# Collecting the output of an expert block in PSUM by identity products

### What does this kernel compute?

```python
x = L0_attn_x                                   # (4, 512, 128)
h = _layernorm(x) * (1 + ca) + sa
x = x + ga * attention(h)                       # x2 in the kernel
h = _layernorm(x) * (1 + cb) + sb
# gb: (4, 1, 128), one row per batch, with |gb| >= 0.25
gate_scores = softmax(h @ gate_w + gate_b)      # 8 experts
top_g, top_i = top_k(gate_scores, 2)
e = relu(h @ w1 + b1) @ w2 + b2                 # every expert, w1 128x512, w2 512x128
return x + gb * sum(top_g[..., None] * take(e, top_i), axis=2)
```

### Which lines change?

The output of each half batch is collected in one PSUM bank, divided by `gb`: the bias product and `x2 / gb`, the latter through a product with the identity matrix, are started after the last expert tile. When a part's picks are there, they are added in the same bank by identity products, one for each pick, or one for both in parts 1, 3 and 5, where VectorE adds the two picks first. One VectorE operation per part multiplies the bank by `gb` on the way to SBUF. During the tiles VectorE computes `1 / gb` once and `x2 / gb` for each batch; GpSimd's part in the mixing is gone.

```diff
@@ -140,6 +140,7 @@
         hotg = ring("hotg", 2, [P, TPB, TOP_K, E])
         dense = [sb(f"dense{b}", [P, TPB, E]) for b in range(B)]
         denseT = sb("denseT", [TPB * E, B, P])
+        inv_gb = sb("inv_gb", [P, B, P])
 
         nt, cend, cst, rel, left, taken = (sb(n, [1, E]) for n in ("nt", "cend", "cst", "rel", "left", "taken"))
         cnt = ring("cnt", len(PLANS), [1, E])
@@ -160,6 +161,7 @@
         y = ring("y", RING, [P, P])
         y01 = [w1_sb[:, 2 * b:2 * b + 2].rearrange("p e h -> p (e h)").rearrange("p (t k d) -> p t k d", t=TPB, k=TOP_K)
                for b in range(B)]
+        out_rows = [x_all[:, b] for b in range(B)]
         rows_dram = nc.dram_tensor("rows_dram", (EMPTY + P, ROW), F32, kind="Internal").ap()
         y_dram = nc.dram_tensor("y_dram", (N * TOP_K, P), F32, kind="Internal").ap()
 
@@ -167,7 +169,10 @@
         BV, BM = bank("BV"), bank("BM")
         FX, FG, FY = BT[0], BQ, [BV, BM]
 
-        b2_banks = BS + BS
+        SUM = [BS[0], BS[1], BT[1], BT[0], BQ[0], BQ[1], BM, BV]
+        ADDED = (1, 3, 5)
 
         def tiles(b):
             return b[:, :].rearrange("p (t d) -> p t d", t=TPB)
@@ -186,9 +191,9 @@
             "e8_in e8_ok picks_ok gate_ok rank_psum place_ok slot_ok copy_ok dest_ok "
             "dense_ok "
 
-            "plan_ok pad_ok gT_psum gT_ok b2_psum b2_step b2_done "
-            "xtT_psum xtT_ok w1_ok h_psum relu_ok out_psum y_ok picks_sum dve_picks mix_ok o_ok pool_o_ok").split()
+            "plan_ok pad_ok gT_psum gT_ok inv_ok base_ok "
+            "xtT_psum xtT_ok w1_ok h_psum relu_ok out_psum y_ok picks_added sum_psum o_ok").split()
         S = {n: sem(n) for n in names}
         x_in = [sem(f"x_in{b}") for b in range(B)]
         w_in, col_in, small_in, wmod_in, pads_in = (sem(n) for n in ("w_in", "col_in", "small_in", "wmod_in", "pads_in"))
@@ -280,11 +285,8 @@
             for c, (b, half) in enumerate(parts):
                 sp.dma_start(y01[b][:, half], y_t[b, :, half]).then_inc(y_in[c], 16)
             for c, (b, half) in enumerate(parts):
-                if c == len(parts) - 2:
-                    sp.wait_ge(S["pool_o_ok"], 1)
-                else:
-                    sp.wait_ge(S["o_ok"], min(c + 1, len(parts) - 1))
-                sp.dma_start(out_t[b, :, half], xn[b][:, half]).then_inc(out_done, 16)
+                sp.wait_ge(S["o_ok"], c + 1)
+                sp.dma_start(out_t[b, :, half], out_rows[b][:, half]).then_inc(out_done, 16)
             sp.wait_ge(out_done, 16 * len(parts))
 
 
@@ -386,16 +388,6 @@
                 pool.wait_ge(S["y_ok"], j + 1)
                 nc.gpsimd.indirect_dma_start(y_dram, bass.IndirectOffsetOnAxis(xt[i][:, DEST:DEST + 1].bitcast(U32), 0), y[i][:], None,
                                              bounds_check=N * TOP_K - 1, oob_is_err=False).then_inc(y_out[i], 16)
-            pool.wait_ge(S["b2_done"], B)
-            for c in range(1, len(parts) - 1):
-                b, half = parts[c]
-                pool.wait_ge(y_in[c], 16)
-                nc.gpsimd.tensor_tensor(xn[b][:, half], y01[b][:, half, 0], y01[b][:, half, 1], ALU.add).then_inc(S["picks_sum"], 1)
-            b, half = parts[-2]
-            pool.wait_ge(S["mix_ok"], len(parts) - 1)
-            nc.gpsimd.tensor_tensor(xn[b][:, half], xn[b][:, half], x2[:, b, half], ALU.add).then_inc(S["pool_o_ok"], 1)
 
 
         @block.scalar
@@ -713,15 +705,33 @@
                     mm = nc.tensor.transpose(BT[1][0:TPB * E, b * P:(b + 1) * P], dense[b][:].rearrange("p t e -> p (t e)"), ident[:])
                 mm.then_inc(S["gT_psum"], 1)
 
-            def expert_biases(b):
-                if b == 0:
+            def start_sum(c):
+                b, half = parts[c]
+                if c == 0:
                     pe.wait_ge(S["gT_ok"], 1)
                     pe.wait_ge(b2_in, 16 * TPB)
-                if b >= 2:
-                    pe.wait_ge(S["b2_step"], b - 1)
-                nc.tensor.matmul(b2_banks[b][:], denseT[:, b], b2_blocks[:].rearrange("g t d -> g (t d)"), start=True,
-                                 stop=True).then_inc(S["b2_psum"], 1)
+                if c == 3:
+                    pe.wait_ge(S["xtT_ok"], TILES)
+                if c >= 6:
+                    pe.wait_ge(S["y_ok"], TILES - 1 + (c - 6))
+                nc.tensor.matmul(SUM[c][:, 0:2 * P], denseT[:, b], b2_blocks[:, half].rearrange("g t d -> g (t d)"),
+                                 start=True, stop=False)
+                pe.wait_ge(S["base_ok"], b + 1)
+                nc.tensor.matmul(SUM[c][:, 0:2 * P], ident[:], x2[:, b, half].rearrange("p t d -> p (t d)"), start=False, stop=False)
+            def sum_picks(c):
+                b, half = parts[c]
+                out_cols = SUM[c][:, 0:2 * P].rearrange("p (t d) -> p t d", t=2)
+                pe.wait_ge(y_in[c], 16)
+                if c in ADDED:
+                    pe.wait_ge(S["picks_added"], ADDED.index(c) + 1)
+                    mm = nc.tensor.matmul(out_cols, ident[:], xn[b][:, half], start=False, stop=True)
+                else:
+                    for k in range(TOP_K):
+                        mm = nc.tensor.matmul(out_cols, ident[:], y01[b][:, half, k], start=False, stop=k == TOP_K - 1)
+                mm.then_inc(S["sum_psum"], 1)
 
             pe.wait_ge(S["silu_ok"], 1)
             for i, n in enumerate((0, 1, 3, 4)):
@@ -820,9 +830,10 @@
                 step(j)
                 if j == 8:
                     gates_transposed()
-                if j in (11, 17):
-                    expert_biases((j - 11) // 3)
-                    expert_biases((j - 11) // 3 + 1)
+            for c in range(len(parts)):
+                start_sum(c)
+            for c in range(len(parts)):
+                sum_picks(c)
 
 
         @block.vector
@@ -1157,43 +1168,30 @@
 
                     dve.wait_ge(S["gT_psum"], 1)
                     nc.vector.tensor_copy(denseT[:].rearrange("g b p -> g (b p)"), BT[1][0:TPB * E, :]).then_inc(S["gT_ok"], 1)
-                if 13 <= j < 21:
-                    b = (j - 13) // 2
-                    if j % 2:
-                        dve.wait_ge(S["b2_psum"], b + 1)
-                        nc.vector.tensor_tensor(xn[b][:], tiles(b2_banks[b]), modB[:, b, GB:GB + 1].broadcast_to([P, TPB, P]),
-                                                ALU.mult).then_inc(S["b2_step"], 1)
-                    else:
-                        dve.wait_ge(S["b2_step"], b + 1)
-                        nc.vector.tensor_tensor(x2[:, b], x2[:, b], xn[b][:], ALU.add).then_inc(S["b2_done"], 1)
+                if j == 12:
+                    nc.vector.reciprocal(inv_gb[:], modB[:, :, GB]).then_inc(S["inv_ok"], 1)
+                if 13 <= j < 13 + B:
+                    b = j - 13
+                    if b == 0:
+                        dve.wait_ge(S["inv_ok"], 1)
+                    nc.vector.tensor_tensor(x2[:, b], x2[:, b], inv_gb[:, b:b + 1].broadcast_to([P, TPB, P]),
+                                            ALU.mult).then_inc(S["base_ok"], 1)
 
             def add_picks(c):
                 b, half = parts[c]
                 dve.wait_ge(y_in[c], 16)
-                nc.vector.tensor_tensor(xn[b][:, half], y01[b][:, half, 0], y01[b][:, half, 1], ALU.add).then_inc(S["dve_picks"], 1)
+                nc.vector.tensor_tensor(xn[b][:, half], y01[b][:, half, 0], y01[b][:, half, 1], ALU.add).then_inc(S["picks_added"], 1)
 
             def finish(c):
                 b, half = parts[c]
-                dve.wait_ge(S["mix_ok"], c + 1)
-                nc.vector.tensor_tensor(xn[b][:, half], xn[b][:, half], x2[:, b, half], ALU.add).then_inc(S["o_ok"], 1)
-            last = len(parts) - 1
-            dve.wait_ge(S["b2_done"], B)
-            add_picks(0)
-            for c, (b, half) in enumerate(parts):
-                if c == last:
-                    add_picks(c)
-                if c in (0, last):
-                    dve.wait_ge(S["dve_picks"], 1 if c == 0 else 2)
-                else:
-                    dve.wait_ge(S["picks_sum"], c)
-                nc.vector.tensor_tensor(xn[b][:, half], xn[b][:, half], modB[:, b, GB:GB + 1].broadcast_to([P, TPB // 2, P]),
-                                        ALU.mult).then_inc(S["mix_ok"], 1)
-                if c and c != last:
-                    finish(c - 1)
-            finish(last)
+                dve.wait_ge(S["sum_psum"], c + 1)
+                nc.vector.tensor_tensor(out_rows[b][:, half], SUM[c][:, 0:2 * P].rearrange("p (t d) -> p t d", t=2),
+                                        modB[:, b, GB:GB + 1].broadcast_to([P, TPB // 2, P]), ALU.mult).then_inc(S["o_ok"], 1)
+            for c in range(len(parts)):
+                if c + 1 in ADDED:
+                    add_picks(c + 1)
+                finish(c)
```

### Where does the old version spend its time?

How to read it: one execution, slowest core, us unless ns; L and a number is a source line. 1 busy time by engine, 2 the same in 40 slices (tenths; PEclk the granted TensorE clock), 3 DMA queues, 4 the chain that set the end, 5 groups by cost and what they waited for, 6 DMA issues and landing times.

```text
span 178.0 us, 3943 instructions
## 1 busy us (share of the span) xinstructions
PE 140.6 (79%) x1034; PEld 118.3 (66%) x1034; DVE 120.5 (68%) x555; ACT 82.6 (46%) x215; POOL 93.1 (52%) x126
## 2 busy tenths in 40 slices
PE   7499999998967854896999999999999999900000
PEld 2344586674857743795999699699999999900000
DVE  6468689597699989399685379587556566503780
ACT  2013764788763622654465266256555666100000
POOL 6230362503878778767777625525545445541730
PEclk9858999999997555599999999999999999975555
DMA  4989900000111013515444322221120000008851
GB/s 121 258 288 354 286 27 19 6 0 2 47 49 60 30 62 80 148 45 129 140 126 119 107 63 61 62 61 49 42 78 28 30 26 33 25 0 248 280 150 29
DMA packets 19830, 16.76 MB, mean 94 GB/s; under 512 B 3727, under 2 KB 16598, under 8 KB 19810
## 3 DMA queue, kind: packets, MB, share of 16 engines
q1 hardware_dynamic: 16434, 11.89, 23.9%
q0 software_dynamic: 2272, 4.24, 7.1%
q10 hardware_dynamic: 1104, 0.40, 0.9%
HBM read 10.64 MB, written 6.33 MB: 95 GB/s over the span
## 4 chain that ended last, share of the span: by engine, by line
PE 58%; POOL 11%; DVE 10%; DMA 9%; issue 6%; SPq 2%; ACT 1%; DVEq 0%; POOLq 0%
PE BQ L690 18%; PE BM L704 9%; POOL rows_dram L365 9%; PE BV L704 9%; DMA xc<-in_L_attn_Wo 3%; PE BT L681 2%; DMA w_sb<-y_dram 2%; PE BS L723 2%; DVE xn L1192 2%; PE BQ L567 2%; DVE xn L1178 2%; PE BS L754 2%; DVE relu L1043 2%; PE BQ L570 1%; DMA rows_dram<-rows,slot 1%
## 5 line engine op out<-in xcount | busy, mean ns | idle before, releaser
L1043 DVE TENSOR_SCALAR relu<-BQ,b_cols 128x128 f32<-128x128 f32 x156 | 43.9, 345 | 26.2 <-PE BQ L690 25.8
L387 POOL DMA_INDIRECT y_dram<-y,xt x39 | 38.3, 982 | 32.0 <-ACT y L467 22.3
L690 PE MATMUL BQ<-xtT,w_now 128*128 128x128 f32 x312 | 43.1, 283 | 0.9 <-ACT xtT L461 0.6
L690 PEld LDWEIGHTS BQ<-xtT,w_now 128*128 128x128 f32 x312 | 39.3, 198 | 2.8 <-issue 2.8
L365 POOL DMA_INDIRECT rows_dram<-rows,slot x32 | 32.0, 999 | 16.6 <-issue 8.8
L457 ACT ACTIVATE w_now<-w_sb 128x512 f32 x39 | 24.4, 628 | 8.7 <-issue 8.7
L461 ACT ACTIVATE xtT<-BT 128x128 f32<-128x128 f32 x39 | 10.8, 277 | 25.9 <-PE BT L681 25.9
L704 PE MATMUL BV<-w_sb,relu 128*128 x160 | 21.3, 276 | 0.3 <-DVE relu L1043 0.2
L704 PE MATMUL BM<-w_sb,relu 128*128 x152 | 20.2, 276 | 1.1 <-DVE relu L1043 1.1
L704 PEld LDWEIGHTS BV<-w_sb,relu 128*128 128x128 f32 x160 | 19.4, 192 | 0.8 <-issue 0.8
L704 PEld LDWEIGHTS BM<-w_sb,relu 128*128 128x128 f32 x152 | 18.5, 192 | 1.3 <-issue 1.3
(11 more groups left out here) (194 smaller groups left out, 234.5 us busy)
## 6 DMA issues: line engine op xcount, KB each, us to landing
xt<-rows_dram SPq DMA_DIRECT2D x39, 65.0 KB, 1.9
w_sb<-in_L_ffn_w SPq DMA_DIRECT2D x1, 2048.0 KB, 10.7
w_sb<-y_dram SPq DMA_DIRECT2D x8, 256.0 KB, 5.1
x_all<-in_L_attn_x SPq DMA_DIRECT2D x4, 256.0 KB, 5.5
out_x<-xn SPq DMA_DIRECT2D x8, 128.0 KB, 1.8
y_dram<-y,xt POOLq DMA_INDIRECT x39, 2.3
rows_dram<-pad_rows SPq DMA_DIRECT2D x9, 65.0 KB
rows_dram<-rows,slot POOLq DMA_INDIRECT x32, 2.4
```

Of the source, the lines that this page charges most:

```text
L387: nc.gpsimd.indirect_dma_start(y_dram, bass.IndirectOffsetOnAxis(xt[i][:, DEST:DEST + 1].bitcast(U32), 0), y[i][:], None, bounds_check=N * ...
L690: mm = nc.tensor.matmul(FG[u][:, k * P:(k + 1) * P], w1_now[u][:, k * P:(k + 1) * P], xtT[u][:], start=True, stop=True)
L1043: ins = nc.vector.tensor_scalar(relu[u][:, k], FG[u][:, k * P:(k + 1) * P], b1_e[:, k:k + 1], 0.0, ALU.add, ALU.max)
```

### How long did it take before?

| what | value |
|---|---|
| device time, median of 3 | 179.33 us (179.09 to 179.97) |
| the profiled execution's own time | 179.86 us |
| its span | 178.0 us |
| TensorE matmul busy | 140.6 us (79%) |
| VectorE busy | 120.5 us (68%) |
| end of the last expert product, by the chain | 154.60 us |
| first and last issue of a load of picks | 159.55 and 163.1 us, each a median of 5.1 us to landing |
| VectorE operations on 128x512 for the biases (L1164, L1168) | 0.68 us each |
| start of the last VectorE operation, and its length | 172.64 us, 0.42 us |
| last issue of a store | 173.1 us, median 1.8 us to landing |

### What did the forecast say?

TensorE bounds the loop, to about 150.8 us; starting products run until 158.4, identity products until 164.6. The last load puts VectorE's end at 165.9; 4.9 more give a span of about 171. Predicted: 172.7 us, between 171.0 and 176.0.

### What happened to the run time?

Faster: a run takes 2.8% less time than it did.

The change made the kernel faster: 175.0 us median of four runs (173.68 to 178.32), beside 179.21 us for the kernel before. The ratio is 0.9723, with a 95% interval of 0.9677 to 0.9769, and leaves out the run of 178.32 us, which fell in a slower state; 0.9723 of 179.21 us is 174.2 us. The profiled execution took 175.46 us, with a span of 172.7 us, 5.3 us less than before.

What follows compares the result with a forecast made beforehand.

Steps and rivals of the forecast that it cites:

- the bias products stood in TensorE's way: In the loop: two pairs of 512-column bias products stop the expert tiles 1.91 us each; without them it ends 3.8 us earlier.
- that VectorE has room for the reciprocal in one tile: In the loop: VectorE swaps eight operations of 0.68 us for a reciprocal and four multiplications, with room for one per tile.
- a way to lose: Strongest way to no gain: half clock from the first load, plus a 4 us reciprocal stopping expert tiles 2.5 us; 180 us.
- the end of the last expert product: End of the expert tiles: TensorE's matmuls run without a gap up to 154.6 us before the change, about 150.8 after.
- that the sixteen starting products take 7.6 us and cost nothing: Behind the loop: sixteen 256-column products last until about 158.4, when the first load lands too, so they cost nothing.
- The 0.48 us for one: Behind the loop: time of one 256-column starting product, from 0.96 us for a 512-column one.
- the clock: TensorE behind the loop: 13 identity products take 6.2 us if it stays at full clock; this was the doubt.
- the half clock that was priced at 176.3 us of span: Behind the loop: if waits for loads make the clock fall, 13 products take 12.5 us; span about 176.3, still shorter.
- The 3.5 us: Kernel before, TensorE: the clock fell to half some 3.5 us after TensorE had gone idle.
- why VectorE ended late before: Mixing before: VectorE ended at 173.06 because operations took 0.94 us beside GpSimd's and it had two for each part.
- the last 4.9 us, for store and end, stay: End of the program: store and end still take 4.9 us after VectorE's last operation, giving a span of about 171.
- the last load: Mixing: the last load lands at about 164.4, needs 0.96 us more and 0.45 on VectorE, which ends at 165.9.

### Why was the prediction right in its direction and lucky in its size?

**The main cause.** The kernel became 5.3 us of span shorter (ratio 0.9723) because GpSimd has no more work near the end, 2.7 us, and because the expert tiles end 2.2 us earlier: the bias products' two stops of 2.1 us are gone, and the reciprocal made one of 2.0. The mixing itself gave only 0.4 us: from the first issue of a load to SyncE's last drain it is 15.55 us before (159.55 to 175.1) and 15.2 after (157.32 to 172.5). Shown for GpSimd: one memset of a single column on GpSimd behind the seventh part of the changed kernel raised its span from 172.7 to 175.7 us. The kernel before, with GpSimd's additions given to VectorE and the rest kept, took 175.06 us (ratio 0.975), about what the whole change gave, though 0.9 us of its 5.1 us of span arose before the first expert product. The part of the loop is read from the two traces; no run put the bias products back alone.

**Right: the bias products stood in TensorE's way.** They were said to stop the tiles for 1.91 us twice, 3.8 us in all, and the tiles now pass without those stops. The stops had cost a little more, 2.1 us each: in the kernel before it is 5.89 us over the first one, by these lines of TensorE's timeline, where two tiles take 3.79.

```profile
97.36 1.06 PE L690 MATMUL BQ<-xtT,w_now 128*128 128x128 f32 x8
...
103.25 1.06 PE L690 MATMUL BQ<-xtT,w_now 128*128 128x128 f32 x8
```

**Wrong: that VectorE has room for the reciprocal in one tile.** The prediction gave it room for one operation in each tile. A tile takes 1.90 us and its four relus 1.05 (100.46 to 101.51), which leaves 0.85 us, and the reciprocal took 3.34 us. It had been set equal to the 0.68 us of a multiplication of the same shape, and was named only as a way to lose, with 4 us for itself and 2.5 us for the tiles; that is what came, with 2.0 us for the tiles. In four parts of 0.94 us (the relu behind one began 0.86 us after it, 99.27 to 100.13) it cost the tiles nothing, and the kernel took 172.74 us (ratio 0.9627). By its two widths the reciprocal costs about 6.2 ns a column ((3.34 - 0.94) us / 384 columns), the multiplication about 1.0 ((0.68 - 0.42) us / 256 columns). The Trainium skill ("VectorE: DVE Perf Modes", section "First, the fixed hardware budget") says that a reciprocal is an iterative division with a repeat count of 8; the measured factor of six over a multiplication fits that, and no run here shows the count itself.

**Wrong: the end of the last expert product.** The 154.60 us came from the chain of waits, which ran through the last product but one. The last one only began at 154.71 us and lasted to 155.86, by the second of these lines of TensorE's timeline before, and so the products behind it were set about 1.2 us too early.

```profile
153.53 1.06 PE L704 MATMUL BM<-w_sb,relu 128*128 x8
154.71 1.15 PE L704 MATMUL BV<-w_sb,relu 128*128 x8
```

**Wrong: that the sixteen starting products take 7.6 us and cost nothing.** They took 9.9 us, from 153.60 to 163.53, and the first part's picks waited for them. The 0.48 us for one was a quarter of the 1.91 us of two bias products of 512 columns in succession (99.34 to 101.25), a stretch in which the weights changed their shape once. Here weights of 32 rows and of 128 rows take turns at every product, and each turn leaves about 0.2 us of weight load uncovered: a load of the other shape starts with its product (154.85), one of the same shape 0.2 us ahead of it (163.32 for 163.53). With all bias products first the same sixteen took 7.2 us and the kernel 172.58 us (ratio 0.9609). The Trainium skill ("TensorE: Matmul & The Clock Gate", section "The mechanism" of Part 3, on packing small matmuls) says that a weight load runs ahead of a product in flight when it goes to rows that don't conflict with it, or to a background buffer, and, further on, that it overlaps only when the row group differs. The loads of equal rows were covered here (0.43 us a product), so that last rule doesn't hold for this kernel, and the switch between row groups that share rows is what was not covered.

**Right: the clock.** It was said to stay full if TensorE stayed busy; the granted clock was 1.00 from 157 to 168 us, with TensorE busy for 10.85 of the 11 us, and the half clock that was priced at 176.3 us of span did not come. The 3.5 us that the prediction counted from TensorE's last work to the fall of the clock before were counted from 154.60, while the last product lasted to 155.86, so TensorE had been idle for less.

**Half right: why VectorE ended late before.** That was put down to operations of 0.94 us beside GpSimd's and to two of them for each part. With GpSimd's additions given to VectorE, three for each part, all took 0.41 to 0.43 us, and VectorE ended 12.0 us after the first issue of a load (158.67 to 170.64) instead of 13.5 (159.55 to 173.06). GpSimd's share in the work was what cost time, and not the count.

**Wrong: that the last 4.9 us, for store and end, stay.** From VectorE's last operation to the end of the span it took 4.9 us before and 2.3 after. 2.7 us of the 4.9 were GpSimd's drain, which the page doesn't count as busy and the chain of waits doesn't show. The prediction saw GpSimd leave the mixing, and credited that only with VectorE's operations of 0.94 us becoming 0.42.

**The sum.** The sixteen starting products were to begin at 150.8 us and began at 153.60, and they took 2.3 us longer than said, so the picks began 5.1 us late. VectorE was to end at 165.9 us, set by the last load, and ended at 170.4, 4.5 us late, set by TensorE, which went through the picks from 163.53 on without waiting for a load. The rest of the span was 2.6 us shorter than said. The span came out at 172.7 instead of 171, and the time, 175.0 us, inside the range of 171.0 to 176.0, through errors that half cancelled.

### What carries over to other kernels?

Read the closing instructions of every engine, not only the last computation: an engine whose drain is long must get its last instruction early, even if another engine then does more. Before moving work into a gap, take its time from a row of the same operation and width, and take the spacing of products from rows in which the weights change in the same way. When an edit gives what was hoped for, undo its main idea and keep its side effects; here the kernel with the side effect alone (GpSimd idle at the end) took 175.06 us, beside 175.0 for the whole change.

### What did the runs show of the hardware that was not expected?

- GpSimd's drain at the end of the program ended 5.8 to 5.9 us after GpSimd's last instruction: a scatter (155.84, then 161.7), an addition (171.87, then 177.8) or a memset of 0.10 us (169.56, then 175.4). VectorE's drain took 0.46 us and SyncE's 0.013.
- A reciprocal took 3.34 us for 512 columns and 0.94 for 128; a multiplication of 512 columns took 0.68.
- float32 products of 256 columns came every 0.43 us when the weights had the same rows as those before, and every 0.63 when weights of 32 and of 128 rows took turns.
